# Count stage of a four-layer graph network: who makes the node comparisons of every second stripe

## The diff under test

For odd stripes the node comparison is made by GpSimd, in three operations of 125 columns (one for each edge tile), instead of by VectorE in one operation of 375. VectorE keeps the node comparison of even stripes and the pair comparisons of all. GpSimd starts stripe w when the matmuls of stripe w-2 are done; TensorE waits for both makers of an odd stripe.

```diff
@@ counts
+            @block.gpsimd
+            def _(pool):
+                for w in range(1, NW, 2):
+                    if w >= 2:
+                        pool.wait_ge(win_r, w - 1)
+                    for k in range(SPAN):
+                        last = nc.gpsimd.tensor_scalar(ohs[:, w % 2, k], nodes[:], slot(1, w)[:, k:k + 1], None, ALU.is_equal)
+                    last.then_inc(odd_made, 1)
+
             @block.vector
             def _(dve):
                 V_ = nc.vector
...
                 for w in range(NW):
                     if w >= 2:
                         dve.wait_ge(win_r, w - 1)
-                    V_.tensor_tensor(ohs[:, w % 2], nodes[:, None, :].to_broadcast([128, SPAN, P]),
-                                     slot(1, w)[:, :, None].to_broadcast([128, SPAN, P]), ALU.is_equal)
+                    if w % 2 == 0:
+                        V_.tensor_tensor(ohs[:, w % 2], nodes[:, None, :].to_broadcast([128, SPAN, P]),
+                                         slot(1, w)[:, :, None].to_broadcast([128, SPAN, P]), ALU.is_equal)
                     for k in range(SPAN):
                         last = V_.tensor_scalar(ohp[:, w % 2, k], pairs[:], slot(0, w)[:, k:k + 1], None, ALU.is_equal)
                     last.then_inc(oh_made, 1)
...
                     pe.wait_ge(oh_made, w + 1)
+                    if w % 2:
+                        pe.wait_ge(odd_made, w // 2 + 1)
                     for k in range(SPAN):
                         last = nc.tensor.matmul(PS[w % 2][0:P, 0:WC], ohs[:, w % 2, k], ohp[:, w % 2, k], start=(k == 0), stop=(k == SPAN - 1))
                     last.then_inc(win_r, 1)
```

More of the change, by code:

```diff
@@ L706, in counts @@
         scat = wcol[:].rearrange("p a r -> p (a r)").bitcast(i32)[:, 0:2 * TILES].rearrange("p (k t) -> p k t", k=2)
-        names = ("oh_made", "win_r", "win_out", "late_r", "x_made", "x_prod", "x_added", "gap_r", "eq_r", "eq_used", "outs", "chain", "dve_did")
-        (oh_made, win_r, win_out, late_r, x_made, x_prod, x_added, gap_r, eq_r, eq_used, outs, chain, dve_did) = (sem("w_" + n) for n in names)
+        names = ("oh_made", "odd_made", "win_r", "win_out", "late_r", "x_made", "x_prod", "x_added", "gap_r", "eq_r", "eq_used", "outs", "chain", "dve_did")
+        (oh_made, odd_made, win_r, win_out, late_r, x_made, x_prod, x_added, gap_r, eq_r, eq_used, outs, chain, dve_did) = (sem("w_" + n) for n in names)
         d_in = [sem(f"w_d{i}") for i in range(RD)]
```

## The computation

```python
edge_index = jnp.stack([src, dst])
h = jnp.maximum(_layernorm(x, axis=-1), 0.0)
x = x + _L0_gnn_ref(h, src, dst, ...)        # att-weighted segment_sum over edges
x = x + _L1_gnn_ref(h, edge_index, ...)      # segment_sum(msg, dst), 3 layers
x = x + _L2_gnn_ref(h, edge_index, ...)      # segment_sum(m[src], dst), 5 steps
x = x + _L3_gnn_ref(h, edge_index, edge_weight, ...)
```

## Baseline

| | before |
|---|---|
| median of 3 runs | 2357.51 us (2356.08 to 2372.35) |
| the profiled execution | span 2356.0 us |
| PE busy over the span | 2171.9 us (92%) |
| DVE busy over the span | 1015.3 us (43%) |
| ACT busy over the span | 775.2 us (33%) |
| POOL busy over the span | 668.2 us (28%) |
| node comparisons, line 760 | 157 x 542 ns, from 83.9 to 278.3 us |
| pair comparisons, line 763 | 471, busy 135.1 us |
| stripe matmuls, line 848 | 471, busy 132.2 us, idle before them 18.6 us |
| cast of the stripe, line 816 | 157, busy 93.2 us, idle before them 60.4 us |

### One profiled run, no edit

One profiled execution on the slowest core, in us unless ns is written; L12 is line 12 of the kernel. 1 busy time (PEld: TensorE's weight loads), 2 busy tenths in 40 slices (PEclk: granted clock), 3 DMA queues, 4 the chain that ended last, 5 costly groups with the idle time before them and its releaser, 6 DMA issues.

```text
span 2356.0 us, 27771 instructions
## 1 busy us (share of the span) xinstructions
PE 2171.9 (92%) x9986; PEld 1195.9 (51%) x9987; DVE 1015.3 (43%) x2793; ACT 775.2 (33%) x1421; POOL 668.2 (28%) x495
## 2 busy tenths in 40 slices
PE   5899698999899995979999999999999999989998
PEld 3444387555455543444455544555455544555444
DVE  8799899999735563331212211221212111213202
ACT  3677587989723332221111111110111110113100
POOL 3000001010234443334444344434434344440000
PEclk9999956999999997999999999999999999999999
DMA  6200091445311123332222322222222221236582
GB/s 185 70 8 8 11 306 45 153 147 192 120 9 1 28 36 84 60 78 46 31 45 44 67 43 31 47 62 47 31 44 44 63 43 18 33 56 205 219 303 79
DMA packets 185687, 185.13 MB, mean 79 GB/s; under 512 B 110525, under 2 KB 172575, under 8 KB 181610
## 3 DMA queue, kind: packets, MB, share of 16 engines
q1 hardware_dynamic: 119528, 136.57, 18.5%
q0 software_dynamic: 56752, 1.28, 7.5%
q10 hardware_dynamic: 9281, 45.63, 5.3%
HBM read 100.25 MB, written 83.17 MB: 78 GB/s over the span
## 4 chain that ended last, share of the span: by engine, by line
PE 56%; DMA 3%; DVE 1%; issue 1%; ACT 0%; DVEq 0%; ACTq 0%
PE banks L1746 26%; PE banks L1771 21%; PE banks L1868 6%; DMA room<-hnD 3%; PE banks L1824 1%; PE banks L1732 1%; PE banks L1886 0%; PE banks L1833 0%; DMA out_dram<-big 0%; PE banks L1883 0%; DVE HN L2039 0%; DVE banks L2034 0%; ACT banks L1931 0%; DVE HN L2036 0%; PE banks L1849 0%
## 5 line engine op out<-in xcount | busy, mean ns | idle before, releaser
L885 POOL DMA_INDIRECT WT<-lists x321 | 497.1, 1549 | 727.8 <-DMA WT<-lists 720.1
L1746 PE MATMUL banks<-big,room 125*128 125x500 f16 (+1 forms) x3150 | 608.5, 354 | 20.7 <-DMA room<-hnD 16.2
L1746 PEld LDWEIGHTS banks<-big,room 125*128 125x128 f16 x3150 | 306.9, 98 | 312.4 <-DMA room<-hnD 16.9
L1771 PE MATMUL banks<-H,U 128*128 128x500 f32 (+1 forms) x756 | 303.1, 542 | 10.4 <-issue 10.4
L1771 PE MATMUL banks<-aT,V 128*128 128x500 f32 (+1 forms) x756 | 296.5, 539 | 3.0 <-DVE HN L2039 3.0
L1771 PEld LDWEIGHTS banks<-aT,V 128*128 128x128 f32 x756 | 143.3, 190 | 145.3 <-issue 97.7
L1771 PEld LDWEIGHTS banks<-H,U 128*128 128x128 f32 x756 | 142.6, 191 | 140.1 <-issue 102.7
L2027 DVE SCALAR_TENSOR_TENSOR HN<-banks,bh,HN 128x500 f32<-128x500 f32 (+1 forms) x70 | 47.8, 682 | 377.5 <-ACT HN L1929 353.8
L1929 ACT ACTIVATE HN<-banks,bs 128x500 f32<-128x500 f32 (+1 forms) x70 | 44.3, 633 | 381.6 <-PE banks L1771 381.6
L1160 PE MATMUL banks<-room,work 125*128 125x500 f32 (+1 forms) x350 | 153.3, 549 | 8.6 <-ACT room L1085 6.8
L848 PE MATMUL banks<-ohp,ohs 128*125 128x500 f16 x471 | 132.2, 391 | 18.6 <-DVE ohp L763 16.3
(11 more groups left out here) (306 smaller groups left out, 2447.5 us busy)
## 6 DMA issues: line engine op xcount, KB each, us to landing
big<-WT ACTq DMA_DIRECT2D x25, 1562.5 KB, 7.2
WT<-zero SPq DMA_DIRECT2D x39, 980.0 KB, 9.2
hTD<-HN SPq DMA_DIRECT2D x40, 250.0 KB, 2.1
hnD<-stg SPq DMA_DIRECT2D x32, 250.0 KB
room<-hnD SPq DMA_DIRECT2D x4, 2000.0 KB
H<-hTD SPq DMA_DIRECT2D x16, 500.0 KB, 5.0
work<-xhD SPq DMA_DIRECT2D x28, 250.0 KB
hTD<-HN SPq DMA_DIRECT2D x30, 187.5 KB, 2.3
```

Source lines behind the costliest of these rows:

```text
L885: nc.gpsimd.indirect_dma_start(out=WT, out_offset=bass.IndirectOffsetOnAxis(ap=lists[:, 0, t - first:t - first + 1], axis=0), in_=lists[:, ...
L1746: last = nc.tensor.matmul(SUMS[s % 2][half][:, 0:wid(ch)], rows_, A[:, j, cols(ch)], start=(j == 0 and part == 0), stop=(j == T - 1 and pa ...
L1771: last = nc.tensor.matmul(PS[bank][:, 0:w], wt_[:, kt, g:g + 128], v[:, kt, 0:w], start=(n == 0), stop=(n == len(terms) - 1))
```

## Expected

VectorE was taken to bound the count stage at 1.24 us a stripe; work in line made a pair 4.1 us instead of 2.48 us, +125 us, lowered to about +100 us for possible gaps. Forecast 2457 us, range 2390 to 2500 us.

## Timing with the edit

Slower: a run takes 5.1% more time than it did.

The kernel with the change took 2480.22 us (median of 4 runs, 2473.79 to 2486.51), the kernel before 2357.87 us in the same comparison. The ratio is 1.0506, with a 95% interval of 1.0485 to 1.0527: slower by 5%, 122 us. The profiled execution has a span of 2472.9 us; it is one of the two short ones of the four, 117 us longer than the profiled execution of the kernel before (2356.0 us).

A forecast was written before the change was run, and what follows sets the result against it.

The forecast's parts named there:

- VectorE sets the pace: Count stage before the change: VectorE's comparisons bound it, the next stripe beginning 1.24 us after the last, with no gap.
- Taking 0.54 us from every second stripe: VectorE's node comparison leaves odd stripes: 0.27 us a stripe on average, 42 us at most over 157 stripes.
- The work in line: Per stripe pair: VectorE's comparisons 0.86 and 1.4 us, GpSimd 0.95 us, matmuls 0.85 us, one after another, 4.1 us.
- I expect the comparisons of VectorE to shut GpSimd out in the same way: Count stage: GpSimd cannot run beside VectorE's comparisons, as a product took 3.70 us until a gapless VectorE run ended.
- a GpSimd product of 3.70 us: Three-element product that ended as twenty gapless VectorE operations ended; the next such product took 0.19 us.
- 0.3 us for a comparison of 125 columns: Each GpSimd comparison undisturbed, estimated from a 0.24 us write of 125 columns; 0.9 to 1.0 us for three.
- 0.95 us in the line: GpSimd's three comparisons for an odd stripe, placed between VectorE's comparisons and the matmuls.
- VectorE's 2.26 us: VectorE's comparisons for a stripe pair after the change; with GpSimd's 0.95 us the floor if they exclude each other.
- The predicted 4.1 us for a pair of stripes: Count stage with all work in line, where 2.48 us stood: +0.8 us a stripe, +125 us.
- GpSimd operations that might slip into gaps of VectorE: One operation in a gap, or engines alternating: a pair takes 3.2 to 3.8 us, +57 to +105 us.
- the exclusion: Count stage: VectorE's comparisons and GpSimd's operations cannot run at once, so their times add up.
- the time would fall by up to 42 us: Rival without exclusion: VectorE needs 0.97 us a stripe, GpSimd's 0.95 us hides, towards 2320 us; faster by over 1%: 0.06.

## Looking back

### Why the prediction was right in its time and half right in its reasons

The kernel became 122 us slower (2480 us against 2358 us) because GpSimd's node comparisons for an odd stripe stand in line between two sets of matmuls. The odd stripe has one buffer, GpSimd may fill it only when TensorE has finished the odd stripe before, and TensorE can't begin until it is filled. With one more buffer for odd stripes, and the same operations on the same engines, the kernel took 2362.8 us: 117 of the 122 us came from that wait and from the lower clock that went with it.

- **What bounded the kernel before.** The prediction said that VectorE sets the pace at 1.24 us a stripe. It did: VectorE was busy in 100.00 of 100 us, and two stripes took 2.47 us. Taking 0.54 us from every second stripe was real too, but TensorE was busy 94.79 of the same 100 us. With the wait removed by the extra buffer, the pace was again 2.47 us for two stripes: the 0.54 us bought nothing.
- **The work in line.** The prediction put GpSimd and then the matmuls one after the other behind the buffer. This was right and is the main cause. It added VectorE's comparisons to the same line, 0.86 and 1.4 us, and there it was wrong.
- **The step that failed: "I expect the comparisons of VectorE to shut GpSimd out in the same way".** With GpSimd's comparisons made beside the kernel before, for nobody, both engines worked at once: two stripes took 2.76 us, where 2.47 us of VectorE and 1.79 us of GpSimd one after the other would be 4.26 us. The kernel took 2382.1 us, 25 us more than before. So the two slow each other down, but GpSimd is not shut out while VectorE works. Whether they exclude each other for a part of each operation stays open. The row that the prediction leant on, a GpSimd product of 3.70 us beside twenty VectorE operations in another stage, did not carry over.
- **GpSimd's price was mis-sized.** The prediction estimated 0.3 us for a comparison of 125 columns, from a write of 125 columns that took 0.24 us. Undisturbed it took 0.6 us (three in 1.79 us), and 2.0 to 2.4 us for three beside VectorE. The prediction's 0.95 us in the line was really 2.0 to 2.4 us.
- **The clock of TensorE was left out.** In the kernel with the change the granted clock is 0.50, the level of 1.2 GHz, from the start of the stage to its end, and the three matmuls of a stripe take 1.5 us where the prediction kept 0.85 us. Nothing in the prediction asked what the new wait does to the clock. When four spare matmuls filled TensorE's wait for GpSimd, the clock was 1.00 and the kernel took 2428.2 us; where the spare matmuls ended, the clock fell to 0.50 in the next 15 us. With the extra buffer, and so without the wait, it was 1.00 too.

So the time near the forecast is partly luck: VectorE's 2.26 us, which did not stand in the line, was made up for by GpSimd's extra 1.0 to 1.4 us, TensorE's extra 0.65 us and 0.25 us of hand-overs between the two. The predicted 4.1 us for a pair of stripes was 3.93 us; the forecast itself, about +100 us, had been taken lower than this line (+125 us) for GpSimd operations that might slip into gaps of VectorE, a reason that fell with the exclusion. The prediction also said that without the exclusion GpSimd's work would hide and the time would fall by up to 42 us. There was no such exclusion, and the time still rose by 122 us, as the line behind the one buffer and the clock were enough for it.

The loss adds up as follows, by the pace of a pair (2.47 us before, 3.24 us with the wait filled, 3.93 us with the change) over 78.5 pairs: the wait for GpSimd at full clock 60 us, the lower clock 54 us, and about 6 us for the late start of GpSimd. Together that is 120 us, where the count stage of the profiled execution was 118 us longer (from VectorE's first node comparison to GpSimd's first write for the attention layer, 83.9 to 293.7 us before and 86.4 to 414.3 us after) and the median of all runs 122 us. The first two parts are not independent, as the clock came back by itself when the extra buffer took the wait away.

The late start is an observation only. The first GpSimd comparison begins 7.2 us after the stage does, with a change of GpSimd's configuration recorded at 86.4 us and nothing between. The Trainium skill ("GPSIMD Engine Reference", Instruction dispatch) says that the first call to a freshly loaded GpSimd kernel pays a load of code of about 6 us, for which the profile has no visible instruction. The gap here is of that kind and size, but no row shows what fills it. With the extra buffer the kernel had such a gap too, 6.7 us, and kept 5.8 us of loss. No run here took this cost away alone.

### What to carry to other kernels

Before work is moved to another engine, write down the loop that its buffers make: who must finish before it may start, how long it takes there, and who waits for it. An engine that is idle for a whole stage can still be too slow if its operation sits in a loop with one buffer. One more buffer can take the wait away with the operation as slow as it was: here it gave back 117 of 122 us. Price the operation by a run of the same shape on that engine, and ask what the new waits do to TensorE's clock: here three matmuls that the change did not touch went from 0.85 to 1.5 us. And ask what the move can win at best: TensorE was busy for 94.79 of 100 us before, and even with the wait gone the kernel was no faster than before the change (2362.8 us against 2357.0 us).

### What the runs showed of the hardware that was not expected

- TensorE was shown busy for 95.36 of 100 us, and its clock still stayed at 0.50 through the stage; with the waits filled it was shown busy for 95.25 us at 1.00. So the busy time in a profile did not tell which clock TensorE had. The clock was 1.00 in both kernels in which TensorE's wait for GpSimd was filled or taken away; what about the wait holds it down no run isolated.
- GpSimd and VectorE side by side: three GpSimd comparisons 1.79 us alone, 2.60 us beside a VectorE that never paused; three VectorE comparisons of 500 columns 0.86 us alone, 0.99 to 1.02 us beside GpSimd; a VectorE node comparison kept its 0.54 us.
- GpSimd took 0.6 us for a comparison of 125 columns, where VectorE made one of 375 columns in 0.54 us. For the same three edge tiles GpSimd needs 1.79 us.
